# Softmax over edges: masks built once, backward sums by a maximum scan, 1e-16 merged, work split by heads; three edge-product buffers in layer 1

**Profile.** One profiled execution on the slowest core, in us unless ns is written; L12 is line 12 of the kernel. 1 busy time (PEld: TensorE's weight loads), 2 busy tenths in 40 slices (PEclk: granted clock), 3 DMA queues, 4 the chain that ended last, 5 costly groups with the idle time before them and its releaser, 6 DMA issues. The chain is left out here.

```text
span 4494.8 us, 54167 instructions
## 1 busy us (share of the span) xinstructions
PE 3088.4 (69%) x13816; PEld 2035.7 (45%) x13816; DVE 3391.8 (75%) x8722; ACT 2224.8 (49%) x5811; POOL 2762.2 (61%) x2813
## 2 busy tenths in 40 slices
PE   7257776688873666648878688755767887466663
PEld 2145555466662444424444344434554444244441
DVE  9878886899966777668786577779976777775552
ACT  8257776688875888847776011102431111044441
POOL 0077775777747777477775777730017777257776
PEclk9689998899995666667888778877987788688886
DMA  5067776899976889769998566637985666287772
GB/s 153 25 203 253 252 257 215 248 326 323 332 250 216 299 297 302 263 233 358 358 351 306 179 206 209 210 116 266 374 309 183 212 205 212 83 302 255 254 254 83
DMA packets 523629, 1093.75 MB, mean 243 GB/s; under 512 B 144144, under 2 KB 248408, under 8 KB 522735
## 3 DMA queue, kind: packets, MB, share of 16 engines
q1 hardware_dynamic: 432406, 906.28, 59.2%
q0 software_dynamic: 90912, 184.01, 13.5%
HBM read 544.99 MB, written 583.13 MB: 251 GB/s over the span
## 5 line engine op out<-in xcount | busy, mean ns | idle before, releaser
L1884 PE MATMUL psB<-w,hsT 128*128 128x256 f32 x1568 | 565.3, 487 | 0.0
L1859 ACT ACTIVATE hsT<-psA 128x512 f32<-128x512 f32 x224 | 113.5, 542 | 906.7 <-PE psA L1870 897.6
L2112 POOL DMA_INDIRECT out<-C,node_i x392 | 387.5, 989 | 230.1 <-DVE C L2181 116.1
L921 POOL DMA_INDIRECT R<-t,src_i x392 | 398.2, 1016 | 148.1 <-issue 147.8
L683 POOL DMA_INDIRECT R<-in_x,xidx_i x392 | 394.0, 1005 | 141.4 <-issue 141.4
L921 POOL DMA_INDIRECT R<-t,gl_i x392 | 395.3, 1008 | 126.6 <-issue 126.3
L1430 POOL DMA_INDIRECT R<-t,gl_i x392 | 389.0, 992 | 126.7 <-issue 126.7
L1753 POOL DMA_INDIRECT H<-hx,gl_i x392 | 373.1, 952 | 119.5 <-issue 119.5
L1753 POOL DMA_INDIRECT H<-c,gl_i x392 | 372.9, 951 | 119.5 <-issue 119.2
L1884 PEld LDWEIGHTS psB<-w,hsT 128*128 128x128 f32 x1568 | 319.7, 230 | 145.4 <-issue 83.7
L1016 DVE SCALAR_TENSOR_TENSOR R<-R,cont 128x128 f32<-128x128 f32 x782 | 274.6, 351 | 100.0 <-DMA R<-t,gl_i 74.8
(11 more groups left out here) (419 smaller groups left out, 8250.6 us busy)
## 6 DMA issues: line engine op xcount, KB each, us to landing
sums<-R SPq DMA_DIRECT2D x224, 448.0 KB, 4.8
t<-O SPq DMA_DIRECT2D x112, 448.0 KB, 4.5
edge_emb<-E SPq DMA_DIRECT2D x112, 448.0 KB, 4.8
E<-edge_emb SPq DMA_DIRECT2D x112, 448.0 KB, 5.1
vj<-V SPq DMA_DIRECT2D x112, 448.0 KB
V<-vj SPq DMA_DIRECT2D x112, 448.0 KB, 6.8
t<-O SPq DMA_DIRECT2D x56, 462.0 KB, 2.8
xe<-R SPq DMA_DIRECT2D x56, 448.0 KB, 4.2
```

What stands on the lines that cost most here:

```text
L921: nc.gpsimd.indirect_dma_start(R[:, u % GB, j, :], None, table[:, :], bass.IndirectOffsetOnAxis(index[:, t:t + 1], 0)).then_inc(rows_in[u ...
L1884: ins = nc.tensor.matmul(bank[:, j * 2 * P:(j + 1) * 2 * P], hsT[:, v % 2, (lo + j) * P:(lo + j + 1) * P], st.w4[:, conv, 0:2 * P], start= ...
L2112: nc.gpsimd.indirect_dma_start(out[:, :], bass.IndirectOffsetOnAxis(st.node_i[:, t:t + 1], 0), C[:, u % OB, j * P:(j + 1) * P], None, boun ...
```

**Starting point.**

| what | value |
|---|---|
| time, median of 3 runs | 4487.82 us (4478.18 to 4491.72) |
| the profiled execution's own time | 4496.66 us |
| its span | 4494.8 us |
| busy share of the span | PE 69%, DVE 75%, ACT 49%, POOL 61% |
| first softmax phase, first to last DVE operation | 3000.35 to 3065.53 us |
| second softmax phase: the subtraction starts, the reciprocal starts | 3911.6, 3936.0 us |
| score phase of conv 0: DVE idle before its first operation, which starts at 2488.99 | 20.55 us |
| DMA store of edge products, issue to landing, min/median/max | 3.2 / 4.9 / 8.2 us |

**Computes.**

```python
def transformer_conv(x, src, dst, edge_attr, Wq, bq, Wk, bk, Wv, bv, We, Wskip, bskip):
    ...
    e = (edge_attr @ We).reshape(-1, HEADS, C)
    k_j = k[src] + e
    v_j = v[src] + e
    alpha = jnp.einsum('ehc,ehc->eh', q[dst], k_j) / jnp.sqrt(jnp.float32(C))
    amax = jax.ops.segment_max(alpha, dst, num_segments=n)
    expa = jnp.exp(alpha - amax[dst])
    denom = jax.ops.segment_sum(expa, dst, num_segments=n)
    attn = expa / (denom[dst] + 1e-16)
    out = jax.ops.segment_sum(attn[:, :, None] * v_j, dst, num_segments=n)
    return out.reshape(n, HC) + x @ Wskip + bskip
```

**Change tried.** Four masks are made once, in the score phase of conv 0, in tiles that live for the whole program, instead of in each softmax phase; `ends_here` is no longer made. The backward scan of the sums takes the maximum of the carried and the own value, where it added them after a multiplication that had cleared all but the last column of each segment. The addition of 1e-16 is put into two operations that were there. Subtraction, exponent and sums go head by head, with one semaphore step for each head. `part` is no longer cleared. The edge products of layer 1 have 3 buffers instead of 4.

```diff
@@ -872,7 +872,7 @@
     embed = layer == 1
     width = W0COLS if embed else P
     slots = 1 if embed else 2
-    LB, OB, NB, AHEAD, EB, XB, VB = 4, 4, 4, 3, 4, 4, 4
+    LB, OB, NB, AHEAD, EB, XB, VB = 4, 4, 4, 3, 4, 3, 4
     names = (["fence", "step", "own", "xe", "sq", "ve", "sd", "rs", "nm", "tp", "ht", "y", "o", "tail", "rel", "ang", "tenc", "etp",
               "ea", "ey", "eo", "o2", "tx"]
              + [f"rs{k}" for k in range(GB)] + [f"{n}{k}" for n in ("ld", "st", "sx", "lv") for k in range(4)] + [f"{n}{k}" for n, c in (("ms", EB), ("es", XB)) for k in range(c)])
@@ -1836,6 +1836,17 @@
                     st.alpha[:, :, u * J:(u + 1) * J].rearrange("p h t -> p t h"),
                     dots[:, v % 2, :].rearrange("p (t h) -> p t h", h=HEADS), scale, None, ALU.mult))
 
+            def masks():
+
+                for side, inside in enumerate((st.in_first, st.in_last)):
+                    own.link(nc.vector.tensor_scalar(st.pen_in[:, side, :], inside[:, :], BIG, -BIG, ALU.mult, ALU.add))
+                own.link(nc.vector.tensor_scalar(st.in_neither[:, :], st.in_last[:, :], -1.0, 1.0, ALU.mult, ALU.add))
+                own.link(nc.vector.tensor_tensor(st.first_only[:, :], st.in_first[:, :], st.in_neither[:, :], ALU.mult))
+                own.link(nc.vector.tensor_tensor(st.in_neither[:, :], st.in_neither[:, :], st.first_only[:, :],
+                                                 ALU.subtract))
+
+            if conv == 0:
+                masks()
             for k in range(NU + 1):
                 cols = fill(k) if k < NU else iter(())
                 next(cols, None)
@@ -2361,27 +2372,14 @@
         top = sb("top", [P, 2, H])
         both = sb("both", [P, 2, 2 * H])
         part = sb("part", [P, 2 * H])
-        pen_in = sb("pen_in", [P, 2, EC])
-        out_of = sb("out_of", [P, 2, EC])
-        first_only, ends_here = sb("first_only", [P, EC]), sb("ends_here", [P, EC])
         block = ctx.enter_context(nc.Block())
-        inside = (st.in_first, st.in_last)
 
         @block.vector
         def _(dve):
             own = Chain(dve, s["step"])
             link = own.link
 
-            for side in range(2):
-                link(nc.vector.tensor_scalar(pen_in[:, side, :], inside[side][:, :], BIG, -BIG,
-                                             ALU.mult, ALU.add))
-                link(nc.vector.tensor_scalar(out_of[:, side, :], inside[side][:, :], -1.0, 1.0,
-                                             ALU.mult, ALU.add))
-
-            link(nc.vector.tensor_tensor(first_only[:, :], st.in_first[:, :], out_of[:, 1, :], ALU.mult))
-            link(nc.vector.tensor_tensor(out_of[:, 0, :], out_of[:, 0, :], out_of[:, 1, :], ALU.mult))
-            link(nc.vector.tensor_scalar(ends_here[:, :], st.contn[:, :], -1.0, 1.0, ALU.mult, ALU.add))
-            only_in = (first_only[:, :], st.in_last[:, :])
+            only_in = (st.first_only[:, :], st.in_last[:, :])
 
             for h in range(H):
                 link(nc.vector.tensor_tensor_scan(fwd[:, h, :], st.pen[:, :], st.alpha[:, h, :], -BIG,
@@ -2406,21 +2404,17 @@
                                              ALU.max))
             for h in range(H):
                 for side in range(2):
-                    link(nc.vector.scalar_tensor_tensor(seg[:, h, :], pen_in[:, side, :], top[:, side, h:h + 1],
+                    link(nc.vector.scalar_tensor_tensor(seg[:, h, :], st.pen_in[:, side, :], top[:, side, h:h + 1],
                                                         seg[:, h, :], ALU.add, ALU.max))
-            link(nc.vector.tensor_tensor(st.alpha[:, :, :], st.alpha[:, :, :], seg[:, :, :], ALU.subtract))
-            nc.vector.memset(part[:, :], 0.0).then_inc(s["x"], 1)
-            dve.wait_ge(s["x"], 1)
-            dve.wait_ge(s["e"], 1)
+                nc.vector.tensor_tensor(st.alpha[:, h, :], st.alpha[:, h, :], seg[:, h, :], ALU.subtract
+                                        ).then_inc(s["x"], 1)
+            dve.wait_ge(s["x"], H)
             for h in range(H):
+                dve.wait_ge(s["e"], h + 1)
                 link(nc.vector.tensor_tensor_scan(fwd[:, h, :], st.cont[:, :], st.alpha[:, h, :], 0.0,
                                                   ALU.mult, ALU.add))
-
-            link(nc.vector.tensor_tensor(fwd[:, :, :], fwd[:, :, :],
-                                         ends_here[:, :].unsqueeze(1).broadcast_to([P, H, EC]), ALU.mult))
-            for h in range(H):
                 link(nc.vector.tensor_tensor_scan(seg[:, h, ::-1], st.contn[:, ::-1], fwd[:, h, ::-1], 0.0,
-                                                  ALU.mult, ALU.add))
+                                                  ALU.mult, ALU.max))
             link(nc.vector.tensor_scalar(part[:, 0:H], seg[:, :, 0], 1.0, None, ALU.mult))
 
             link(nc.vector.tensor_scalar(part[:, H:2 * H], seg[:, :, EC - 1], st.two_ended[:, 0:1], None,
@@ -2428,21 +2422,23 @@
             nc.vector.memset(both[:, :, :], 0.0).then_inc(s["t"], 1)
             dve.wait_ge(s["t"], 1)
             dve.wait_ge(s["u"], 1)
-            link(nc.vector.tensor_copy(top[:, :, :].rearrange("p s h -> p (s h)"), st.psB[:, 0, 0:2 * H]))
-            link(nc.vector.tensor_tensor(seg[:, :, :], seg[:, :, :],
-                                         out_of[:, 0, :].unsqueeze(1).broadcast_to([P, H, EC]), ALU.mult))
+            link(nc.vector.tensor_scalar(top[:, :, :].rearrange("p s h -> p (s h)"), st.psB[:, 0, 0:2 * H], 1e-16, None,
+                                         ALU.add))
+            link(nc.vector.scalar_tensor_tensor(seg[:, :, :], seg[:, :, :], 1e-16,
+                                                st.in_neither[:, :].unsqueeze(1).broadcast_to([P, H, EC]),
+                                                ALU.add, ALU.mult))
             for h in range(H):
                 for side in range(2):
                     link(nc.vector.scalar_tensor_tensor(seg[:, h, :], only_in[side], top[:, side, h:h + 1],
                                                         seg[:, h, :], ALU.mult, ALU.add))
-            link(nc.vector.tensor_scalar(seg[:, :, :], seg[:, :, :], 1e-16, None, ALU.add))
             link(nc.vector.reciprocal(fwd[:, :, :], seg[:, :, :]))
             link(nc.vector.tensor_tensor(st.alpha[:, :, :], st.alpha[:, :, :], fwd[:, :, :], ALU.mult))
 
         @block.scalar
         def _(act):
-            act.wait_ge(s["x"], 1)
-            act.activation(st.alpha[:, :, :], st.alpha[:, :, :], ACT.Exp).then_inc(s["e"], 1)
+            for h in range(H):
+                act.wait_ge(s["x"], h + 1)
+                act.activation(st.alpha[:, h, :], st.alpha[:, h, :], ACT.Exp).then_inc(s["e"], 1)
 
         @block.tensor
         def _(pe):
@@ -2496,6 +2492,8 @@
         st.dstf, st.ew, st.rel, st.lastf = (sb(n, [P, EC]) for n in ("dstf", "ew", "rel", "lastf"))
         st.cont, st.contn, st.pen, st.penn = (sb(n, [P, EC]) for n in ("cont", "contn", "pen", "penn"))
         st.in_first, st.in_last = sb("in_first", [P, EC]), sb("in_last", [P, EC])
+        st.pen_in, st.first_only, st.in_neither = (
+            sb("pen_in", [P, 2, EC]), sb("first_only", [P, EC]), sb("in_neither", [P, EC]))
         st.inv_e, st.eps_e, st.last_inv = sb("inv_e", [P, EC]), sb("eps_e", [P, EC]), sb("last_inv", [P, EC])
         st.aux = sb("aux", [P, EC, W0COLS - P])
         st.alpha = sb("alpha", [P, HEADS, EC])
```

**Predicted.** The prediction took each softmax phase as one chain of DVE operations between two barriers. Its terms summed to 7.3 us a phase, twice 14.6 us, giving 4473 us, range 4461 to 4489.

**After the run.** Change in run time: -0.3%.

| | before | after |
|---|---|---|
| time, median of 14 runs | 4484.61 us (4471.31 to 4491.72) | 4470.22 us (4462.22 to 4474.29) |
| ratio, 95% interval | | 0.997 (0.9962 to 0.9979) |
| span of the profiled execution | 4494.8 us | 4467.8 us |
| DVE busy in the first softmax phase | 55.26 us, 67 instructions | 49.68 us, 60 instructions |
| first softmax phase, first to last DVE operation | 3000.35 to 3065.53, 65.18 us | 2988.89 to 3046.50, 57.61 us |

The ratio is worth 13.5 us of 4484.6, by its interval 9.4 to 17.0; the two medians differ by 14.4 us. The two softmax phases together are 7.57 + 7.43 = 15.0 us shorter.

What follows compares the result with a forecast made beforehand.

Steps and rivals of the forecast that it cites:

- masks out of the phase: Start of each softmax phase: seven mask operations before the first scan go, 3.2 us; the five remaining cost nothing in the score phase.
- maxima merged in, subtraction, exponent, `part` not cleared: Middle of each softmax phase: 1.65 us of waiting saved, 0.4 us lost to split subtractions, 0.1 us saved on clearing.
- sums without the multiplication by `ends_here`: Sums of each softmax phase: the multiplication goes with its gap, 1.8 us; a scan with maximum costs the same 0.97 us.
- 1e-16 merged: Each softmax phase: the separate addition goes, 1.0 us, against 0.1 us for a three-operand form; 0.9 us net.
- Exponent by heads: Each softmax phase: DVE's 1.65 us wait for all heads goes; only the last head's is exposed, covered by the first scans.
- The split subtraction: Each softmax phase: four subtractions of 0.57 us, partly overlapped, replace one of 1.79 us, adding 0.2 to 0.5 us.
- Three buffers: Layer 1: a buffer is wanted again 27 us after its first write, free after about 19 us; should not wait.

**Why the prediction was right.**

The main cause of the gain: each of the two softmax phases is one chain of DVE operations between barriers, and the change shortened that chain from 65.18 to 57.61 us and from 65.03 to 57.60 us. That is 15.0 us, and the kernel got 13.5 us faster (ratio 0.997, interval 0.9962 to 0.9979, which is 9.4 to 17.0 us). The prediction summed 14.6 us and said 4473 us; 4470.22 were measured. The 3 us between them are its starting point: it subtracted from 4487.82 us, the median of three runs, where 14 runs gave 4484.61. It put the gain down to this chain alone. With only the fourth edge-product buffer taken away the kernel took 4489.37 us against 4488.72 us, ratio 1.0009 (0.9995 to 1.0022), so the buffers are not behind the gain. No run tests the new places of tiles by themselves; the interval of the gain, less the 15.0 us of the two chains, leaves all other causes together anything from 2.0 us of gain to 5.6 us of loss.

The terms, for the first softmax phase, predicted and measured between the starts of the same operations in the two traces. The last two terms, the multiplication by `ends_here` and the addition of 1e-16, are read from these timelines only; no run puts either back alone.

| term | from, to (before; after) | predicted, us | measured, us |
|---|---|---|---|
| masks out of the phase | 3000.35 to 3003.54; none | 3.2 | 3.19 |
| maximum scans and their join, untouched | 3003.54 to 3024.04; 2988.89 to 3009.39 | 0 | 0.00 |
| maxima merged in, subtraction, exponent, `part` not cleared | 3024.04 to 3032.92; 3009.39 to 3016.72 | 1.35 | 1.55 |
| sums without the multiplication by `ends_here` | 3032.92 to 3042.81; 3016.72 to 3024.78 | 1.8 | 1.83 |
| 1e-16 merged | 3045.62 to 3053.75; 3027.59 to 3034.72 | 0.9 | 1.00 |
| sum | 65.18; 57.61 | 7.3 | 7.57 |

Point by point:

- Masks. That they leave the chain and cost nothing where they go was right, but the room for them was read too wide: of the 20.55 us for which DVE was idle before the score phase's first operation, 13.57 us pass, in the kernel after, before the barrier lets the masks start, and some 7 us are left for their 2.4 us. With the masks alone moved the phases took 62.18 and 62.38 us, and DVE was still idle for 5.03 us behind them in the score phase. Of the 3.19 us, 2.40 are the move of the five operations that stay (put back into the softmax phase, they took 2.40 us there) and 0.8 us are the two operations that are no longer made at all.
- Exponent by heads. That only the last head's exponent is exposed and that the first scans cover it was right: with one exponent for all heads put back into the changed kernel, the scan waited 1.65 us for ACT again and the phase grew from 57.61 to 59.23 us. The split subtraction was estimated at 0.2 to 0.5 us more. Measured, four subtractions of 0.57 us take steps of 0.48 to 0.49 us beside the operation that follows them, since that one does not wait; only the last shows its full 0.60 us. 3 x 0.485 + 0.60 = 2.06 us against 1.86 us from the one subtraction to the end of its gap: 0.2 us, the low end of the estimate.
- Sums. A scan that takes the maximum costs what one that adds does, 0.97 us for 392 columns in both, so all of the multiplication by `ends_here`, 1.83 us with its gap, left the chain. A plain two-tensor operation took 0.57 us for the same 392 columns and 1.79 us for 1568, that is 1.04 ns a column over a start of about 0.16 us; with the same start, which is an estimate, a scan takes 2.08 ns a column, twice as much. The Trainium skill says in "DVE: opcode table, instruction layouts, handler registers and perf-mode slots", section "Datapath and trigger behaviour", that the built-in scan runs at half throughput because its result is fed back to an earlier stage. The trace agrees with half the rate, by the estimated 2.08 ns against 1.04 ns a column, and it shows 0.97 us for add and maximum alike.
- 1e-16 merged. The three-operand form with one constant and two tensors took 1.79 us for 1568 columns, the two-operand form's time. So the 0.1 us that the prediction charged for it was wrong, and the term was 1.0 us and not 0.9. Only the three-operand form that scales by a value per partition took longer, 0.63 us against 0.57 us for 392 columns.
- Three buffers. That they would not wait was right, with more room than was worked out: with two buffers the kernel took 4471.5 us, ratio to before 0.996 where three gave 0.997, and ACT's waits in the layer held none for a DMA. The prediction's 19 us until a buffer is free (8.5 us to the first store's issue, 2 for the second, 8.2 to land) had two sizes wrong. The 8.5 us are those of the first unit; in the middle of the layer it was 9.2 us before and 10.1 us with two buffers. The 8.2 us were the landing of a load: the slowest store took 6.6 us before and 7.1 us with two buffers. In the unit read with two buffers both stores were issued 11.2 us after the first write, and with the usual 4.9 us to land the buffer is free after about 16 (an estimate), 2 us before it is wanted again.

The prediction gave a chance of 0.49 to a gain of over 0.3% and 0.44 to a change within 0.3%. The measured ratio is 0.3% to the last digit, and its interval covers both, so these runs do not tell the two apart.

The profiled executions alone would have told a wrong story: their spans differ by 27.0 us, of which 9.3 us lie in phases ahead of the first score phase. The profiles of five kernels with small edits put the first gather of that phase anywhere from 2472.7 to 2485.1 us, while the softmax phases of kernels with the same softmax code agreed to 0.2 us. So the medians and the softmax phases are what measures the change.

**What to carry to other kernels.**

Where one engine works alone between two barriers, as here, an operation that leaves its chain is worth its full duration plus the gap behind it, and the sum read from the timeline came out to some tenths of a microsecond (7.3 us against 7.57); for a change of 0.3% it is a better measure than the total time. Look for the idle stretch of the same engine in an earlier phase and put what is constant there, counting only the idle time behind the barrier that opens the phase, and pass work to the other engine in pieces, so that the consumer waits for one piece only. Before a buffer is given up or kept, read three times from the timeline for one unit, the write, the store's issue and the next write, and take the usual landing beside the slowest, of the stores alone.

**What the runs showed of the hardware that was not expected.**

- A three-operand DVE operation with a constant and two tensors took 1.79 us for 128x1568 f32, the time of the two-operand one; the same kind with a value per partition took 0.63 us for 128x392, where the two-operand one took 0.57 us.
- The wait of DVE at the entry of a softmax phase, from its last operation of the phase before to its first, differed between kernels: 2.57 and 2.52 us before, 1.94 and 2.62 us after, 1.95 and 1.94 us with only the masks moved, 3.03 and 2.88 us with the masks back in the softmax phase, 1.94 and 1.98 us with one exponent for all heads. It hardly scattered between executions of the same softmax code: with three buffers alone it was 2.53 and 2.53 us, and with two buffers 1.95 and 2.60 us, within 0.04 us of the kernels before and after, whose softmax code they have. So it seems to go with the program; what in the program sets it stays open. It is up to 1 us for each phase, as much as one of the terms above, and it is outside the chains as they are measured here: from before to after it is 0.63 us less in the first phase and 0.10 us more in the second.
- Four short exponents of 128x392 took 0.53 us each, 2.12 us together, and one of 128x1568 took 1.51 us: splitting cost ACT 0.6 us, and yet the chain was 1.62 us shorter with the four than with the one.
